# A graph layer on one core: the fifth group summed before two node-block sums, and two waits of VectorE placed later

### What does this kernel compute?

```python
h = jnp.maximum(_layernorm(x, axis=-1), 0.0)          # x: 6250 nodes x 96, f32
msg = jax.nn.relu(h[src] + edge_attr)                 # 106250 edges x 96
aggr = jax.ops.segment_sum(msg, dst, num_segments=6250)   # dst is sorted
g = jax.nn.relu((h + aggr) @ W1 + b1) @ W2 + b2
out = x + (h + jax.nn.relu(g))
```

### What was edited?

`group` gets a flag that leaves out the window sum at its end. VectorE sums the fifth group (`group(NS, 0, 1, adds=False)`) before it adds the windows of the third group, of the tail edges and of the fourth group. In the loop of dense blocks, the first group of each round is taken at the end of the round before, ahead of that round's `finish_block`; the wait for x + h stands directly before `finish_block` instead of ahead of the loop. `finish_block` and `finish_tail` are defined earlier in the text and are otherwise the same.

```diff
-            def group(g, s, rnd, last=False):
+            def group(g, s, rnd, last=False, adds=True):
...
-                if rnd is not FIRST:
+                if rnd is not FIRST and adds:
                     add_window(g - 1, (s - 1) % NS, rnd if s > 0 else rnd - 1)
...
-            for g in range(NS - 1):
+            for g in range(NS - 2):
                 add_window(g, g, FIRST)
...
+            group(NS, 0, 1, adds=False)
+            add_window(NS - 2, NS - 2, FIRST)
             first = dve.value_load(bases[0:1, NG:NG + 1], min_val=0, max_val=N - 1)
             dve.wait_ge(t_multiplied, 1)
...
+            add_window(NS - 1, NS - 1, FIRST)
             for g in range(NS, XR * NS):
-                group(g, g % NS, g // NS)
+                if g > NS:
+                    group(g, g % NS, g // NS)
...
-            dve.wait_ge(xh_in, 32)
             dve.wait_ge(h_stored, 32)
+            group(LAG * NS, 0, LAG)
             with dve.Fori(LAG, ROUNDS) as i:
-                for s in range(NS):
+                for s in range(1, NS):
                     group(i * NS + s, s, i)
+                group(i * NS + NS, 0, i + 1)
+                dve.wait_ge(xh_in, 32)
                 finish_block(i - LAG, 0, i - (LAG - 1))
-            for s in range(PEELED):
+            for s in range(1, PEELED):
                 group(ROUNDS * NS + s, s, ROUNDS, last=s == PEELED - 1)
```

More of the change, by code:

```diff
@@ L902, in _ @@
             nc.vector.tensor_tensor(t_msg[:, :], t_msg[:, :], t_hsrc[:, :], ALU.add).then_inc(t_summed, 1)
[L903 to L908, removed]
             def finish_block(j, k, nth):
@@ L920, in finish_tail @@
                                                ALU.max, ALU.add).then_inc(out_ready, 1)
+            group(NS, 0, 1, adds=False)
+            add_window(NS - 2, NS - 2, FIRST)
+            first = dve.value_load(bases[0:1, NG:NG + 1], min_val=0, max_val=N - 1)
+            dve.wait_ge(t_multiplied, 1)
+            dve.wait_ge(added[NS - 2], 1)
+            nc.vector.tensor_tensor(sums[:, bass.ds(first, WIN)], sums[:, bass.ds(first, WIN)],
+                                    y_ps[0][0:D, 0:WIN], ALU.add).then_inc(t_added, 1)
+            dve.wait_ge(t_added, 1)
+            add_window(NS - 1, NS - 1, FIRST)
             for g in range(NS, XR * NS):
-                group(g, g % NS, g // NS)
+                if g > NS:
+                    group(g, g % NS, g // NS)
                 n = g - NS
```

### What does the profiler show before the change?

One profiled execution on the slowest core, in us unless ns is written; L12 is line 12 of the kernel. 1 busy time (PEld: TensorE's weight loads), 2 busy tenths in 40 slices (PEclk: granted clock), 3 DMA queues, 4 the chain that ended last, 5 costly groups with the idle time before them and its releaser, 6 DMA issues.

```text
span 954.5 us, 20263 instructions
## 1 busy us (share of the span) xinstructions
PE 827.1 (87%) x6751; PEld 666.1 (70%) x6751; DVE 631.9 (66%) x1226; ACT 420.5 (44%) x1113; POOL 703.4 (74%) x742
## 2 busy tenths in 40 slices
PE   0478993999999999999999999998998999989984
PEld 0256882877877787778778778776776777777773
DVE  5995962676686668667666666666666667666751
ACT  4774551434444453344434443344344334434432
POOL 6675776777777777777777777777777777777773
PEclk9978996999999999999999999999999999999995
DMA  8424465333344344343443344443443444344321
GB/s 213 145 44 105 108 200 156 97 89 94 97 99 101 99 99 99 86 107 90 99 101 97 85 101 95 101 101 81 99 101 84 96 101 99 83 99 101 85 69 32
DMA packets 91513, 96.44 MB, mean 101 GB/s; under 512 B 46797, under 2 KB 65871, under 8 KB 90854
## 3 DMA queue, kind: packets, MB, share of 16 engines
q1 hardware_dynamic: 67470, 58.61, 22.4%
q0 software_dynamic: 23424, 35.98, 18.0%
q10 hardware_dynamic: 598, 1.60, 0.8%
HBM read 88.90 MB, written 7.22 MB: 101 GB/s over the span
## 4 chain that ended last, share of the span: by engine, by line
POOL 50%; issue 21%; PE 20%; DVE 5%; ACT 2%; DMA 1%; POOLq 1%; SPq 0%; DVEq 0%
POOL hsrc L455 50%; PE row_ps L1121 15%; PE win_ps L1088 3%; DVE choose L838 1%; DMA xk<-x 1%; DVE stats L718 1%; PE row_ps L1043 1%; DVE table L786 0%; PE tr_ps L1143 0%; ACT sums L587 0%; ACT hk L542 0%; ACT hk L538 0%; DVE e_stats L736 0%; DMA hsrc<-h_rows,idx 0%; DMA idx<-src 0%
## 5 line engine op out<-in xcount | busy, mean ns | idle before, releaser
L455 POOL DMA_INDIRECT hsrc<-h_rows,idx x707 | 677.8, 959 | 228.7 <-issue 214.4
L1121 PE MATMUL row_ps<-table,choose 128*128 128x288 bf16 x4851 | 636.0, 293 | 53.5 <-DVE choose L838 53.2
L1121 PEld LDWEIGHTS row_ps<-table,choose 128*128 128x128 bf16 x4851 | 481.4, 100 | 188.2 <-DVE choose L838 55.9
L838 DVE TENSOR_TENSOR choose<-col_ids,const_ps 128x3200 bf16<-128x3200 bf16 x198 | 349.4, 1786 | 72.7 <-PE row_ps L1121 66.8
L558 ACT ACTIVATE msg<-msg 128x768 f32<-128x768 f32 x103 | 86.8, 843 | 482.6 <-DVE msg L869 482.6
L549 ACT ACTIVATE pick<-node_id,less_rel 128x80 f32<-128x80 f32 x830 | 219.0, 346 | 0.0
L869 DVE TENSOR_TENSOR msg<-msg,hsrc 128x192 f32<-128x192 f32 x400 | 117.0, 354 | 127.8 <-DMA hsrc<-h_rows,idx 123.7
L1088 PE MATMUL win_ps<-pick,msg 128*96 128x80 f32 x1660 | 161.7, 251 | 27.2 <-ACT msg L558 24.5
L1088 PEld LDWEIGHTS win_ps<-pick,msg 128*96 128x96 f32 x1660 | 154.9, 168 | 39.4 <-issue 33.9
L553 ACT ACTIVATE pick<-pick 128x640 f32<-128x640 f32 x104 | 76.5, 736 | 3.3
L913 DVE SCALAR_TENSOR_TENSOR hk<-y_ps,xk 128x192 f32 (+1 forms) x23 | 8.2, 357 | 62.9 <-PE y_ps L1150 62.9
(11 more groups left out here) (123 smaller groups left out, 150.9 us busy)
## 6 DMA issues: line engine op xcount, KB each, us to landing
msg<-edge_attr SPq DMA_DIRECT2D x103, 336.0 KB
hsrc<-h_rows,idx POOLq DMA_INDIRECT x707, 2.5
src_all<-src SPq DMA_DIRECT2D x99, 64.0 KB, 3.0
msg<-edge_attr SPq DMA_DIRECT2D x103, 48.0 KB
xh_rows<-xk SPq DMA_DIRECT2D x1, 2352.0 KB
xk<-xh_rows SPq DMA_DIRECT2D x1, 2304.0 KB
out<-hk SPq DMA_DIRECT2D x24, 96.0 KB
idx<-src SPq DMA_DIRECT2D x103, 3.5 KB
```

Source lines behind the costliest of these rows:

```text
L455: nc.gpsimd.indirect_dma_start(out=hsrc_s[:, j * D:(j + 1) * D], out_offset=None, in_=h_rows, in_offset=bass.IndirectOffsetOnAxis(ap=idx_s ...
L838: nc.vector.tensor_tensor(choose[:, k0:k1, :], col_ids[:, k0:k1, :], src_ps.unsqueeze(1).broadcast_to([P, k1 - k0, P]), ALU.is_equal).then ...
L1121: last = nc.tensor.matmul(row_ps[s % 2][:, 0:PARTS * D], choose[:, k, :], table[:, k, :, :].rearrange("p c d -> p (c d)"), start=(k == 0), ...
```

### What were the times without the change?

| what | value |
|---|---|
| time, median of 3 runs (lowest to highest) | 954.3 us (953.29 to 955.08) |
| the profiled execution: its own time, its span | 956.35 us, 954.5 us |
| mean granted TensorE clock | 0.95 of full speed |
| busy: TensorE / VectorE / ScalarE / GpSimd | 827.1 / 631.9 / 420.5 / 703.4 us |
| chain that ended last, by engine | GpSimd 50%, issue 21%, TensorE 20%, VectorE 5% |

### What happened to the run time?

Faster: a run takes 0.99% less time than it did.

The kernel with the change took 944.51 us (median of 4 runs, 942.89 to 945.95); the kernel before, run beside it, 953.79 us (953.17 to 955.08). The ratio is 0.9901, 95% interval 0.9877 to 0.9924: 9.4 us less, with an interval of 7.2 to 11.7 us. The profiled execution took 943.26 us over a span of 941.5 us, against 956.35 and 954.5 before. The two profiles therefore lie 13.0 us apart in span, more than the medians: the profile of before is one of its slower executions and the profile of after one of the faster.

The account below looks back on a forecast made before the run. The prediction took GpSimd's indirect gathers to bound the kernel: 4.2 us from the first break, 2.7 from the second and nothing from the later finish sum to 6.9 us saved, giving 947.4 us, range 945.0 to 950.5.

Parts of the forecast that it names:

- GpSimd bounds: Where the change acts, GpSimd's indirect gathers, 959 ns each, set the pace; a group of seven takes 8.8 us.
- the later finish of a dense block: In every round of the dense-block loop, removes waits of VectorE and TensorE, which have slack against 8.8 us a group: nothing.
- The term of the fifth group: Break before the ninth group's gathers, 6.2 us too long: list 5.5 us sooner, less 1.3 at the next list; 4.2 remain.
- a next list that would come late: After the ninth group: TensorE starts the next group only about 2.8 us sooner, so its list comes some 1.3 us late.
- the ninth group's list 2.3 us from issue to the gathers: At the first break: the ninth group's list lands 2.3 us after issue; sum at 82.1, list at 84.5.
- the term of the wait for x + h: Second break, 3.0 us too long: with the wait behind four more groups the list is out earlier; 2.7 us saved.
- The bad case: Lists queue behind x + h traffic, gathers lengthen beside a busier VectorE: all taken back and 2 us more, 956.5 us; slower 0.02.

### Why was the prediction wrong, and where it was right?

**What the outcome came from.** The stream had two breaks, one of 6.52 us ahead of the ninth group's gathers, whose list waits for the fifth group's sum, and one of 3.29 us ahead of the 17th group's, whose list waits behind VectorE's wait for x + h. The kernel became 9.4 us faster (interval 7.2 to 11.7), because the stream of indirect gathers on GpSimd, which sets the end, lost the second of its two breaks and, by the execution, half to all of the first: 3.48, 1.41 and 0.30 us were left in the three kernels with the fifth group moved, of which 0.30 is the ordinary gap. With the fifth group's sum moved ahead of the two node-block sums alone the kernel took 5.1 us less (3.3 to 7.0), with the wait for x + h moved behind four more groups alone 5.8 us less (3.6 to 7.9), and with both of them, without the rest of the change, 8.2 us less (5.3 to 11.1; 9.6 by the medians). The finish of a dense block one group later gave 0.6 us, with an interval from 2.7 us faster to 1.4 us slower.

**That GpSimd bounds, and that the later finish of a dense block is worth nothing since VectorE and TensorE have slack: right.** The kernel with only the later finish shows it best. VectorE's wait ahead of the finish fell by 60 us and TensorE's wait for `choose` by 26 us, and the ratio to before is 0.9994 (0.9972 to 1.0015). In all six kernels the end comes 19.4 to 19.6 us after the first gather of the last group.

**The step that failed: the wait for x + h was put at 2.7 us, from its own 3.0 us at the gathers.** Moved alone it gave 5.8 us, and even the low end of the interval, 3.6 us, is over the estimate. I had looked at what the wait does to the list behind it and taken the stream after that as unbroken and equally fast. It was neither. From the 9th to the 104th group the kernel with this wait alone moved took 6.4 us less than before (838.5 against 845.0): 2.9 are the break itself, 1.8 came in the eight groups behind it and 1.8 after them. Before, VectorE's stop of 18.75 us put TensorE and VectorE behind the gathers, and the stream lost more in three ways:

- a gap of 1.55 us instead of 0.30 behind the first gather of the 21st group, at 204.98 us. It stands at the same gather, with 1.63 us, in the kernel with only the fifth group moved, and in none of the four others, in which the wait, the finish or both are moved. I had called it a late list, but it lies between two gathers of one group, which share a list. The profile names nothing that ended it ("issue"), and I can't say what did;
- 0.2 us ahead of the 18th group;
- longer gathers. From the 25th group on, the time of gathers above 0.947 us adds up to 4.08 us in the kernel before and 2.03 in the one with the change, 31 and 12 of them over 0.99 us. The four kernels of the experiments, which ran on one chip, say the same: 5.01 and 4.88 us where the wait stood ahead of the loop, 3.30 and 3.17 us where it was moved, and from the 25th to the 104th group the stream took 695.6 and 695.5 us against 694.1 and 693.7. The traces show where these gathers lie: most of them began while VectorE added gathered rows (last section). From 170 to 930 us, 34, 47 and 35 such gathers took over 0.99 us in the three kernels with the wait ahead of the loop, and 12, 19 and 22 in the three with it moved. That moving the wait shifts VectorE's sums away from the starts of the gathers fits this, but no run tests that step by itself.

In the profiles of before and after, these lie in the 1.6 us up to the 25th group and the 2.1 us behind it, where the forecast had nothing. The gap at the 21st group, in the kernel before:

```profile
204.98 0.94 POOL L455 DMA_INDIRECT hsrc<-h_rows,idx  x1 [1.55 <-issue]
```

**The term of the fifth group, put ahead of two node-block sums (5.5 us, less 1.3 for a next list that would come late): nearly right in sum, for partly wrong reasons.** The 4.2 us lie within the interval of the kernel that moves this alone (3.3 to 7.0), and the profiles of before and after had 6.1 at this break, where TensorE's fetch for the fifth group took 7.79 us in the one and 6.17 in the other, by chance. Taken with that fetch alike, the break shrank by 3.7 us where that fetch was fast (3.95 to 0.30) and by 3.0 to 5.6 where it was slow (6.52 and 7.04 to 3.48 and 1.41). Two steps of it were wrong, and that they cancel is luck too. First, I had TensorE start the next group's fetch 2.8 us sooner and run it at its old length, so that the tenth group's list would come 1.3 us late. The list was in time. The start was right: counted from the start of the fetch before, it fell from 13.69 us to 10.71 in the kernel that moves this alone. The length was not. Before, TensorE stood 2.87 us for `choose` and then ran the fetch in 7.76 us, at a granted clock of 0.57 from 84 to 88 us; with the change it doesn't stand there, and the same fetch took 6.18 us at 1.00. In the three kernels without this move it took 7.76, 7.85 and 8.93 us, in the three with it 6.18 each time, whatever the fetch before it had taken. From the windows of TensorE in the kernel with the change (us, busy, granted clock, DMA share, GB/s):

```profile
68.00:74.00 6.00, 6.00 (x53) 1.00 0.64 176
84.00:88.00 4.00, 4.00 (x39) 1.00 0.49 134
150.00:160.00 10.00, 10.00 (x91) 1.00 0.42 102
```

and of the kernel before:

```profile
68.00:74.00 6.00, 5.82 (x30) 0.50 0.35 55
84.00:88.00 4.00, 3.52 (x16) 0.57 0.19 53
150.00:160.00 10.00, 0.00 (x0) 0.50 0.77 226
```

A granted clock of 0.50 is the lower of TensorE's two levels (1.2 GHz), 1.00 the higher (2.4 GHz). After a stop the fetch pays at the lower level: 7.76 against 6.18 us for the same 49 matmuls. The Trainium skill, "TensorE: Matmul & The Clock Gate", Part 1 (the HAM clock gate), has an idle array fall to half its clock; this trace agrees, with 0.50 in the stretch from 150 to 160 us in which TensorE did nothing.

Second, I gave the ninth group's list 2.3 us from issue to the gathers, as before. In the kernel with both moves and the finish left where it was it took 4.9 us (issued at 79.44, gather at 84.38), with the fifth group moved alone 5.3. The list now follows 0.5 us behind the last of the attribute loads of two groups on the same queue, where before it came 6.0 us behind it. That the list queues behind them is inferred from that order. It was made up for by VectorE's sum being ready sooner than I had put it: at 79.3 and 80.7 us in these two kernels, not at 82.1.

**The forecast of 947.4 us, 945.0 to 950.5, lay 2.9 us too high.** It expected 6.9 us where 9.4 were measured; the term of the wait for x + h was short by 3.1 us, and the fifth group's by 0.9, while the two moves together gave less than the sum of each alone (10.9 us against 9.4 for the whole). The intervals are too wide to show that difference by themselves, but the trace has a reason for it: with the fifth group first the second break already fell from 3.29 to 1.64 us. The bad case that I had named (956.5 us; 2 us over before would be 956.3), lists stuck behind the traffic of x + h and gathers lengthened by a busier VectorE, did not come: with the change the 17th group's list was issued at 142.30 us, its gathers began at 157.88 without a wait, and fewer gathers were lengthened, not more.

**The spread of one kernel.** The kernel before took 950.3 to 956.47 us in 14 runs. Three kernels with the same order of work up to the first break (before, only the wait moved, only the finish moved) had a first break of 6.52, 7.04 and 3.95 us; the fifth group's fetch ran in 7.79, 8.03 and 6.17 us. The granted clock of TensorE from 68 to 72 us was 0.50 in the first two and 1.00 in the third. So a part of the spread can come from the level of TensorE's clock in the few us that lead up to the break, where the gathers wait on a chain through TensorE. How large a part is not known: in the third the second break was 1.1 us longer than before and took some of it back.

### What carries over to other kernels?

Follow the bounding engine's own stream from group to group (start of the nth transfer, before and after) rather than its busy share: each break in it is worth about its length, and stops of the other engines count only where they reach that stream. Here 60 us less of VectorE's waiting for finished blocks gave nothing that could be measured. Where a wait stops the slower partners of the bounding stream for long, price not only the break behind it but also the stretch in which they catch up, for the stream can lose as much again there (here 3 us at the break and some 3 behind it). And a stretch in which an engine ran at the lower clock after a stop must not be carried over at its old length when the stop itself goes.

### What did the runs show of the hardware that was not expected?

VectorE's additions of two tiles in SBUF hold up GpSimd's gathers. In the kernel before, from 170 to 930 us, 68 gathers began while L869 (`msg + hsrc`, both in SBUF) ran; 34 of them took over 0.99 us, their mean was 1.008 us. Of the 251 that began inside `choose` (L838, one operand in PSUM) and the 200 that began inside no operation of VectorE, none did, with a mean of 0.946. With the longer addition of x + h it is plainer; from the timeline of the kernel with the change:

```profile
94.38 2.04 POOL L455 DMA_INDIRECT hsrc<-h_rows,idx  x1 [0.30 <-issue]
94.39 1.14 DVE L932 TENSOR_TENSOR xk<-xk,hk 128x960 f32<-128x960 f32 x1
```

The gather that began together with the addition took 2.04 us instead of 0.95, the addition's 1.14 us more. Four of the five pieces of x + h cost a gather this, 4.3 us in all on the bounding engine; moving these additions was not tried. Before the change it was much the same, 3.7 us, so the gain doesn't come from there. The Trainium skill, "SBUF — State Buffer", section "SBUF: two separate sides", says that VectorE and GpSimd share a pair of ports under an exclusive lock, which an operation of VectorE with two SBUF inputs takes against a GpSimd operation that reads SBUF, and that the other blocks fully. The trace agrees for these additions: they lengthen gathers by up to 0.2 us (L869) and up to 1.1 us (x + h). They are not the only ones. Of the 25 gathers that began during a window sum (L886, one input in PSUM) 2 took over 0.99 us, and both began 0.04 us before the operation that follows, L830, which subtracts a column of scalars from one 128x128 tile. In all six kernels 16 gathers that began during a window sum took over 0.99 us (up to 1.11), and each began 0.01 to 0.04 us before L830, as here with only the wait for x + h moved:

```profile
263.53 1.10 POOL L455 DMA_INDIRECT hsrc<-h_rows,idx  x1 [0.30 <-issue]
263.54 0.27 DVE L830 TENSOR_SCALAR src_off<-src_all,row 128x128 bf16<-128x128 int32 x1
```

Why only some of the gathers that begin there are held up is open.
